# Four fused layers: first-trip order of transfers and instance norm, one wait moved, a new merge of two stages, new filler counts

## The edit

In the first trip only: SyncE issues the writes of q's parts for element 0 before the reads of the k stack (which wait for the k parts to be written); VectorE computes the instance norm right behind the split of q, ahead of the scores, and ScalarE its square root there. In all trips the waits of the first `t` phase for all maxima (`m_parts`) and for v squared (`vsq_ready`) move to the first pv product. `AMONG` is a new merge of A into B. `WARM` has new counts. By the merged orders, and leaving out the entries that have no spare bank or no TensorE phase, the fillers issued are: first A 125 before, 353 after; each middle trip 81 before, 398 after; last B 256 before, 653 after; in all 624 before, 2200 after.

```diff
-        AMONG = (... (1, ('max', 0, 0)), (2, ('exp', 1, 3)), (3, ('sums', 1)), (1, ('turn', 1, 3)), (1, ('ctx', 1, 0)),
-                 (1, ('ctx', 1, 1)), (1, ('hat', 1, 1)), (4, ('max', 2, 1)), (1, ('move', 2)), (1, ('exp', 2, 2)),
-                 (1, ('score', 3, 0)), (1, ('max', 3, 0)), ... (2, 'og'), (1, 'wo'))
+        AMONG = (... (1, ('max', 0, 0)), (3, ('turn', 1, 2)), (2, ('turn', 1, 3)), (2, ('ctx', 1, 0)), (2, ('res', 1)),
+                 (1, ('norm', 1)), (2, ('move', 2)), (1, ('query', 1)), (1, ('turn', 2, 1)), (1, ('score', 3, 0)),
+                 (1, ('turn', 2, 2)), (1, ('max', 3, 0)), ... (2, 'og'), (1, ('ln', 4)))
...
-        WARM = {"first A": {... ('s', 1, 3): 2, ('max', 1): 4, ('t', 0, 0): 8, ('t', 0, 2): 20, ('t', 0, 3): 4, ...
+        WARM = {"first A": {... ('s', 1, 0): 10, ('s', 1, 1): 7, ('s', 1, 2): 1, ('s', 1, 3): 2,
+                        ('s', 1, 4): 8, ('s', 1, 5): 4, ('s', 1, 6): 1, ('s', 1, 8): 1,
+                        ('s', 1, 9): 9, ('s', 1, 10): 5, ('s', 1, 11): 5, ('s', 1, 12): 2,
+                        ('s', 1, 13): 9, ('s', 1, 14): 3, ('s', 1, 15): 6, ('max', 1): 11,
+                        ('t', 0, 0): 10, ('t', 0, 2): 11, ('t', 0, 3): 4, ...
...
-                "B": {... ('tail', 1): 5, ('exp', 2, 0): 1, ('hat', 1, 1): 6, ('score', 3, 0): 4, ...
+                "B": {... ('exp', 1, 3): 24, ('sums', 1): 5, ('turn', 1, 3): 4,
+                        ('ctx', 1, 0): 3, ('tail', 1): 5, ('max', 2, 0): 11, ('exp', 2, 0): 20,
+                        ('res', 1): 24, ('norm', 1): 19, ('score', 2, 1): 6, ('exp', 2, 1): 22,
+                        ('hat', 1, 1): 18, ('max', 2, 1): 8, ('move', 2): 21, ('query', 1): 2,
+                        ('turn', 2, 1): 1, ('exp', 2, 2): 24, ('score', 3, 0): 1,
+                        ('exp', 2, 3): 10, ('sums', 2): 1, ...
...
 # sp_stage_a
-            sp.wait_ge(k_out, due(k_out, it, K_SLOTS * 16))
-            for i in range(NSPLIT):
-                sp.dma_start(KS[NSPLIT * D1 * i:NSPLIT * D1 * (i + 1), :, :],
-                             k_dram[i:i + NSPLIT].rearrange("s d h n -> (s d) h n")).then_inc(stack_in, 16)
+            def read_keys():
+                sp.wait_ge(k_out, due(k_out, it, K_SLOTS * 16))
+                for i in range(NSPLIT):
+                    sp.dma_start(KS[NSPLIT * D1 * i:NSPLIT * D1 * (i + 1), :, :],
+                                 k_dram[i:i + NSPLIT].rearrange("s d h n -> (s d) h n")).then_inc(stack_in, 16)
+            if it:
+                read_keys()
             yield "q"
             sp.wait_ge(qp_ready, due(qp_ready, it, 1))
             for b in range(PAIR):
                 for part in range(NSPLIT):
                     sp.dma_start(q_dram[b, part].rearrange("d h n -> h d n"),
                                  QKP[:, 0, part, b * N:(b + 1) * N]).then_inc(q_out[b], 16)
+                if it == 0 and b == 0:
+                    read_keys()
...
 # act_stage_a, phase "q" (and no longer in phase "norm" of the first trip)
+            if it == 0:
+                act.wait_ge(ivar_ready, due(ivar_ready, it, 1))
+                nc.scalar.activation(IST[:, 6, :], IST[:, 5, :], ACT.Sqrt).then_inc(istd_ready, 1)
...
 # dve_stage_a, phase "q"; moments() and unit() are the instructions of phases "norm" and "unit"
             split(0).then_inc(qp_ready, 1)
+            if it == 0:
+                moments()
+                unit()
...
 # pe_stage_a, phases "t"
                     if h == 0:
                         pe.wait_ge(maxp_in[b], due(maxp_in[b], it, 16))
-                        if b == 0:
-                            pe.wait_ge(m_parts, due(m_parts, it, PAIR))
-                            pe.wait_ge(vsq_ready, due(vsq_ready, it, 1))
...
                     if h >= G and h % G == G - 1:
                         t = h // G - 1
                         n = b * HT + t
+                        if n == 0:
+                            pe.wait_ge(m_parts, due(m_parts, it, PAIR))
+                            pe.wait_ge(vsq_ready, due(vsq_ready, it, 1))
```

More of the change, by code:

```diff
@@ L329, in four_layers @@
         assert len(set(PHASES_A)) == len(PHASES_A) and len(set(PHASES_B)) == len(PHASES_B)
[L332 to L340, removed]
+        AMONG = ((2, ('ln', 0)), (1, ('hat', 0)), (2, ('score', 0, 0)), (1, ('max', 0, 0)), (3, ('turn', 1, 2)),
+                 (2, ('turn', 1, 3)), (2, ('ctx', 1, 0)), (2, ('res', 1)), (1, ('norm', 1)), (2, ('move', 2)),
+                 (1, ('query', 1)), (1, ('turn', 2, 1)), (1, ('score', 3, 0)), (1, ('turn', 2, 2)), (1, ('max', 3, 0)),
+                 (1, ('turn', 2, 3)), (2, ('ctx', 2, 1)), (1, ('exp', 3, 2)), (1, ('turn', 3, 1)), (2, ('sums', 3)),
+                 (2, ('turn', 3, 3)), (1, ('ln', 2)), (3, ('hat', 2)), (3, ('ff', 0)), (1, ('ff', 1)), (3, ('ff', 3)),
+                 (1, ('ln', 3)), (5, 'xi'), (2, 'tx'), (1, ('mix', 0)), (4, ('mix', 1)), (6, ('mix', 2)), (1, ('mix', 3)),
+                 (3, 'td1'), (2, 'r3'), (2, ('spread', 0, 0)), (4, ('spread', 0, 1)), (2, ('spread', 1, 0)), (1, 'sum'),
+                 (1, 'g3'), (5, 'bonus'), (1, 'centre'), (1, 'gvar'), (2, 'og'), (1, ('ln', 4)))
         def order():
@@ L349, in order @@
                 x for phase in PHASES_B for x in [("B", phase)] + [("A", p) for p in after.get(phase, [])]]
-        WARM = {"first A": {'pg': 20, 'mt': 1, 'bt': 2, 'q': 6, ('s', 0, 0): 24, ('s', 0, 3): 1, ('s', 0, 5): 1,
[5 rows of a table removed]
[L357 to L362, removed]
[6 rows of a table removed]
[L369 to L374, removed]
@@ new lines, in four_layers @@
+        WARM = {"first A": {'pg': 16, 'mt': 3, 'k': 6, 'bt': 10, 'y': 1, 'q': 16, ('s', 0, 0): 11, ('s', 0, 5): 3,
[13 rows of a table added]
+                "last B": {('ln', 0): 23, ('hat', 0): 22, ('q', 0): 5, ('max', 0, 0): 18, ('exp', 0, 1): 15, ('move', 0): 4,
+                        ('exp', 0, 2): 22, ('exp', 0, 3): 17, ('kv', 1): 1, ('max', 0, 1): 23,
+                        ('turn', 0, 1): 2, ('turn', 0, 2): 8, ('sums', 0): 18, ('max', 1, 0): 11,
+                        ('ctx', 0, 0): 3, ('exp', 1, 0): 3, ('ctx', 0, 1): 2, ('exp', 1, 1): 7,
+                        ('move', 1): 12, ('exp', 1, 2): 2, ('res', 0): 1, ('norm', 0): 3,
+                        ('turn', 1, 1): 7, ('hat', 1, 0): 1, ('exp', 1, 3): 12, ('query', 0): 2,
+                        ('sums', 1): 11, ('turn', 1, 3): 4, ('score', 2, 0): 1, ('tail', 1): 8,
+                        ('max', 2, 0): 16, ('exp', 2, 0): 11, ('norm', 1): 2, ('exp', 2, 1): 11,
+                        ('hat', 1, 1): 16, ('turn', 2, 0): 1, ('max', 2, 1): 19, ('move', 2): 6,
+                        ('query', 1): 2, ('turn', 2, 1): 1, ('exp', 2, 2): 11, ('exp', 2, 3): 9,
+                        ('turn', 2, 2): 7, ('ctx', 2, 0): 7, ('sums', 2): 3, ('max', 3, 0): 7,
+                        ('turn', 2, 3): 2, ('score', 3, 1): 1, ('exp', 3, 0): 5, ('exp', 3, 1): 4,
+                        ('tail', 2): 5, ('max', 3, 1): 14, ('move', 3): 24, ('exp', 3, 2): 8,
+                        ('turn', 3, 1): 1, ('exp', 3, 3): 2, ('turn', 3, 2): 4, ('res', 2): 11,
+                        ('sums', 3): 6, ('turn', 3, 3): 5, ('tail', 3): 4, ('res', 3): 16,
+                        ('ln', 2): 9, ('hat', 2): 21, ('ff', 0): 3, 'ff2': 5, ('ln', 3): 5,
+                        ('hat', 3): 10, 'xi': 24, 'tx': 13, ('mix', 0): 7, ('mix', 1): 3,
+                        ('mix', 2): 3, 'ruk': 8, ('spread', 0, 0): 7, ('spread', 0, 1): 9,
+                        ('spread', 1, 0): 1, ('spread', 1, 1): 15, 'sum': 2, 'centre': 13,
[6 rows of a table added]
+                        ('s', 1, 10): 3, ('max', 1): 1, 'norm': 5, 'unit': 24, ('t', 0, 0): 3,
[11 rows of a table added]
+                        ('max', 0, 0): 10, ('score', 1, 0): 24, ('exp', 0, 0): 16,
+                        ('exp', 0, 1): 7, ('move', 0): 17, ('exp', 0, 2): 9, ('exp', 0, 3): 3,
+                        ('kv', 1): 10, ('max', 0, 1): 12, ('turn', 0, 0): 21, ('score', 1, 1): 19,
+                        ('turn', 0, 2): 7, ('sums', 0): 9, ('max', 1, 0): 16, ('turn', 0, 3): 3,
+                        ('ctx', 0, 0): 19, ('exp', 1, 0): 1, ('ctx', 0, 1): 13, ('exp', 1, 1): 23,
+                        ('turn', 1, 0): 6, ('tail', 0): 2, ('move', 1): 18, ('exp', 1, 2): 7,
+                        ('res', 0): 8, ('norm', 0): 13, ('turn', 1, 1): 24, ('hat', 1, 0): 1,
+                        ('turn', 1, 2): 9, ('exp', 1, 3): 24, ('sums', 1): 5, ('turn', 1, 3): 4,
+                        ('ctx', 1, 0): 3, ('tail', 1): 5, ('max', 2, 0): 11, ('exp', 2, 0): 20,
+                        ('res', 1): 24, ('norm', 1): 19, ('score', 2, 1): 6, ('exp', 2, 1): 22,
+                        ('hat', 1, 1): 18, ('max', 2, 1): 8, ('move', 2): 21, ('query', 1): 2,
+                        ('turn', 2, 1): 1, ('exp', 2, 2): 24, ('score', 3, 0): 1,
+                        ('exp', 2, 3): 10, ('sums', 2): 1, ('turn', 2, 3): 4, ('score', 3, 1): 2,
```

(42 more changed lines are left out.)

## The program it belongs to

```python
# L0: non-local block, linear attention; x is 8 x 128 x 256
x = bn(conv_w(theta(x) @ phi(ctx) @ g(ctx))) + x
# L1: 16 heads of 8 channels, 256 x 256 scores per head and element
q, k, v = Wq x + bq, Wk ctx + bk, Wv ctx + bv
attn = softmax(where(kv_mask, (q * scale)^T k, -inf))
mean, ex2 = attn v, attn (v * v);  std = sqrt(relu(ex2 - mean^2))
xn = masked_instance_norm(x, mask)          # (x - mean) / sqrt(var + eps), along the 256 columns
x = (xn * std + mean) * mask
# L2: self attention, cross attention (16 heads of 16), MLP, three layer norms
# L3: a recurrent (scan) block with token mixing, group norm, gating, and a squared-ReLU feed forward, two layer norms
```

## Where the time went without the edit

| | |
|---|---|
| time, median of 3 | 826.32 us (825.03 to 836.0) |
| profiled execution | 828.23 us; span 826.1 us |
| TensorE matmuls busy | 666.4 us (81%) |
| VectorE busy | 540.4 us (65%) |
| ScalarE busy | 352.7 us (43%) |
| mean granted TensorE clock | 0.933 |
| chain that ended last | PE 54%, DVE 30%, ACT 7%, issue 3%, DMA 3%, POOL 2% |

### Profiler output for the unedited kernel

One profiled execution on the slowest core, in us unless ns is written; L12 is line 12 of the kernel. 1 busy time (PEld: TensorE's weight loads), 2 busy tenths in 40 slices (PEclk: granted clock), 3 DMA queues, 4 the chain that ended last, 5 costly groups with the idle time before them and its releaser, 6 DMA issues.

```text
span 826.1 us, 11976 instructions
## 1 busy us (share of the span) xinstructions
PE 666.4 (81%) x4568; PEld 479.1 (58%) x4568; DVE 540.4 (65%) x1122; ACT 352.7 (43%) x955; POOL 166.7 (20%) x148
## 2 busy tenths in 40 slices
PE   6297777878899688878899688778899688887796
PEld 4133456656567466656567466556566476665575
DVE  4194358887549668897549668987549647834554
ACT  1004527444544246554634247454543247651113
POOL 5000005320033105220024005320114014501210
PEclk9757989989899899999999899999999899999989
DMA  2682016000000106000000115000000000000000
GB/s 63 155 339 77 1 55 136 7 3 1 4 1 1 35 28 136 21 3 2 2 1 8 29 47 135 1 3 3 1 1 8 1 13 1 2 1 1 0 1 13
DMA packets 15769, 27.69 MB, mean 34 GB/s; under 512 B 2893, under 2 KB 13693, under 8 KB 14333
## 3 DMA queue, kind: packets, MB, share of 16 engines
q1 hardware_dynamic: 11360, 16.80, 8.6%
q10 hardware_dynamic: 3648, 9.55, 3.2%
q0 software_dynamic: 704, 0.59, 0.3%
HBM read 21.41 MB, written 5.51 MB: 33 GB/s over the span
## 4 chain that ended last, share of the span: by engine, by line
PE 54%; DVE 30%; ACT 7%; issue 3%; DMA 3%; POOL 2%; SPq 1%; ACTq 0%; DVEq 0%
PE PB L1245 6%; PE PB L1259 5%; DVE MX L754 4%; PE PB L1370 3%; DVE AREA_B L1002 3%; PE PA L1201 3%; PE PB L1303 3%; PE PA L1088 3%; PE PB L1332 3%; PE PA L1187 2%; PE PB L1318 2%; PE PB L1340 2%; PE PB L1438 2%; DVE AREA_C L876 2%; PE PB L1448 2%
## 5 line engine op out<-in xcount | busy, mean ns | idle before, releaser
L566 ACT ACTIVATE AREA_A<-PA 128x512 f32<-128x512 f32 x128 | 70.9, 595 | 56.4 <-PE PA L1187 56.1
L754 DVE TENSOR_REDUCE MX<-PA 128x2 f32<-128x512 f32 x128 | 80.9, 680 | 20.1 <-PE PA L1161 19.5
L1088 PE MATMUL PA<-ident 128*128 128x256 bf16 x499 | 76.1, 291 | 13.5 <-DVE X L812 8.9
L1161 PE MATMUL PA<-KS,QS 96*128 96x256 bf16 x256 | 52.7, 321 | 22.9 <-DMA QS<-q_parts 15.2
L1088 PEld LDWEIGHTS PA<-ident 128*128 128x128 bf16 x499 | 49.8, 104 | 29.6 <-DVE X L812 9.9
L608 ACT ACTIVATE AREA_B<-AREA_B,NMX 128x128 f32<-128x128 f32 x128 | 49.5, 390 | 13.6 <-DVE NMX L884 13.6
L487 POOL TENSOR_TENSOR AREA_B<-AREA_B,LNT 128x512 f32<-128x512 f32 x16 | 20.2, 1269 | 171.4 <-DVE AREA_B L971 171.1
L1187 PE MATMUL PA<-QS,KS 128*128 128x256 bf16 x256 | 46.7, 294 | 8.5 <-ACT AREA_A L566 6.6
L608 ACT ACTIVATE AREA_C<-AREA_C,NMX 128x128 f32<-128x128 f32 x128 | 49.5, 390 | 4.3 <-DVE NMX L884 3.4
L1002 DVE TENSOR_TENSOR_SCAN AREA_B<-WS,AREA_B 128x256 f32<-128x256 f32 x64 | 51.0, 855 | 0.5
L1161 PEld LDWEIGHTS PA<-KS,QS 96*128 96x128 bf16 x256 | 23.0, 106 | 43.0 <-DVE MX L754 22.3
(11 more groups left out here) (270 smaller groups left out, 1510.4 us busy)
## 6 DMA issues: line engine op xcount, KB each, us to landing
KS<-k_parts SPq DMA_DIRECT2D x12, 384.0 KB
QS<-q_parts SPq DMA_DIRECT2D x24, 192.0 KB
k_parts<-AREA_A SPq DMA_DIRECT2D x20, 128.0 KB, 2.4
W<-in_w_ff_dram ACTq DMA_DIRECT2D x2, 1024.0 KB, 11.6
W<-in_w_dram ACTq DMA_DIRECT2D x1, 2048.0 KB, 16.9
q_parts<-AREA_A SPq DMA_DIRECT2D x24, 64.0 KB, 2.1
WH<-in_wh_dram ACTq DMA_DIRECT2D x1, 1536.0 KB, 6.4
CTX<-in_ctxt_dram SPq DMA_DIRECT2D x4, 256.0 KB, 2.8
```

Of the source, the lines that this page charges most:

```text
L566: nc.scalar.activation(PT[:, u % (2 * G), :, :], PA[:, u % 2, :], ACT.Exp).then_inc(t_exp, 1)
L754: v.tensor_reduce(MX[:, b, :, h], PA[:, u % 3, :].rearrange("p (q k) -> p q k", q=2), AX.X, ALU.max).then_inc(s_max, 1)
L1088: nc.tensor.matmul(to, pattern[:, 0:128], pattern, start=True, stop=True)
L1161: last = mm(PA[:, u % 3, q * N:(q + 1) * N], QS[0:K_SCORES, b, h, q * 128:(q + 1) * 128], KS[0:K_SCORES, h, b * N:(b + 1) * N], start=True ...
```

## Measured

Change in run time: +13.2%.

The changed kernel takes 937.64 us (median, 933.91 to 940.7) against 825.67 us before (four executions each): ratio 1.132, 95% interval 1.124 to 1.141. It is 112 us slower. The profiled executions have spans of 931.8 us and 826.1 us.

The account below looks back on a forecast made before the run. It took middle trips and last B as a chain alternating between TensorE (54% of the span) and VectorE (30%). Filler costs 24 + 8 + 3 = 35, less 9, less 3, sum +23 us: 849 us, between 815 and 880 us.

Parts of the forecast that it names:

- fillers cost time where they don't fall into a wait: All trips: 1576 more fillers take 173 us of TensorE against 160 us idle, fitting only if every one falls into a wait.
- their time is what costs, not their number: 64-column fillers, follow-up forecast: occupied TensorE time costs, 835 to 870 us; rival, each instruction costs, 920 us or more.
- the size of what comes through: Loss from added fillers: +8 us each middle trip, +8 us last B, +3 us first A, together 35 us.
- the 3 us predicted: First A: +3 us, because fillers stand among scores and products.
- 35 us with the idle time of the whole trip: Each middle trip: 317 more fillers are 35 us of TensorE, which is idle about 33 us of 175 us.
- the 8.8 us of fillers at the projection: Start of cross attention: about 80 fillers between projection and next scores, 8.8 us, partly hidden behind VectorE's layer norm.
- The gain of the first trip: First A: -9 us, some 6 us from moving the instance norm and 3 us from writing q's parts earlier.
- the price of the prediction: TensorE: four fillers back to back take 0.44 us.
- The gain through the clock: Whole kernel: 3 us less for a clock that dips less.
- they give nothing, as predicted: Moved waits, all trips: already over when reached, so they give nothing more.

## Afterwards

### Why the prediction had the direction right and the size wrong

The main cause of the loss is the filler matmuls, unused products that TensorE issues in its program order ahead of a phase. The change raised them from 624 to 2200. With the old counts put back and everything else kept, the kernel took 835.6 us instead of 937.6 us; with the new counts alone put into the kernel before, 936.1 us. Between the profiled executions with the old and the new counts lie 98.4 us: 66 us in the three middle trips, 29 us in the last stage B, 3 us in the first stage A. In the second middle trip 19.5 of its 24.8 us are lost between the end of self attention and the MLP.

- **That fillers cost time where they don't fall into a wait was right.** 56 of them in a row took 6.11 us, 0.109 us each, as the prediction priced them. At the start of cross attention 83 fillers came between the self-attention projection and the second half of the next scores; the scores began 10.7 us behind the start of the projection, not 1.2 us. On the page "TensorE: Matmul & The Clock Gate" of the Trainium skill, section "Step-by-step: what each phase is for", matmuls stay in program order and only weight loads are pulled ahead; this trace agrees: the scores behind the 56 fillers started behind the last of them.
- **That their time is what costs, not their number, was right.** With each filler cut from 256 to 64 columns and all 2200 kept, the kernel took 850.0 us; 56 in a row took 1.63 us, 29 ns each, instead of 6.11 us, 109 ns each. The page "TensorE: Matmul & The Clock Gate" of the Trainium skill, section "Wait — 56ns, not 53.3ns?", gives N / 2.4 GHz + about 2.5 ns from start to start for N columns at the full clock, which makes 109 ns at 256 columns and 29 ns at 64, an estimate from that page; these runs agree.
- **The step that failed is the size of what comes through.** The prediction took 8 us for each middle trip and 8 us for the last stage B, because TensorE was idle 19% of the span. Measured by the profiled executions with the old and the new counts, the middle trips lost 66.3 us in all (22 each) and the last B 28.9 us. The first A lost 3.2 us by this pair, and 8.7 us with the new counts alone in the kernel before; that the 3 us predicted come near the first of these is in part luck. An average of idle time isn't room: from the projection to the second MLP product TensorE was without a matmul for 10.2 us, 274 fillers (308 instead of 34), 29.9 us, were added there, and the stretch grew by 20.5 us. The prediction had the count and the place, but compared 35 us with the idle time of the whole trip, and let part of the 8.8 us of fillers at the projection hide behind the layer norm on VectorE. They didn't hide there, because the norm waited for them too: ahead of it in VectorE's order stand the maxima of a score that TensorE issued behind the 56 fillers. The norm began 7.1 us behind the addition that it needs, and 1.3 us behind it with the old counts.
- **The gain of the first trip, 9 us in the prediction, didn't appear.** With the first-trip changes and the moved waits alone the kernel was the same as before, ratio 1.002 (0.997 to 1.008), and its first A 1.8 us shorter in one profile, less than the 4.8 us by which this first A differed between two kernels. Writing q's parts ahead of the reads did take the 7.54 us write from the chain, but the read of the q stack then took 10.95 us instead of 4.63 us, and the scores began 2.5 us later. The instance norm left the chain between the maxima and the exponentials, and fillers that had run in its shadow took part of its place: 8 and 20 of them, 1.71 us and 2.70 us. The first 8 took 0.21 us each, twice the price of the prediction, at a granted clock of 0.51 (60 to 70 us).
- **The gain through the clock, 3 us in the prediction, isn't separated by any run.** The granted clock did rise, from 0.933 to 0.961 with the new counts; it was 0.914 with the old counts in the new merge, so the 102 us between those two are net of what the clock gave back. What goes with a lower clock is seen within one execution: with the old counts in the new merge the stretch from the second layer's output to the second MLP product took 103.6 us in the second middle trip (clock 0.97) and 108.3 us in the third (0.91), the same instructions. In the first A the fillers lifted the clock from 0.50 to 1.00 between 50 and 60 us, and nothing was gained there: before, the chain in that stretch ran mostly through VectorE's reductions, and now it runs through them too and from 56.40 us through the transfers of the maxima.
- **The new merge has no large part.** With the old counts, the new merge and the first-trip changes came out at ratio 1.006 (1.002 to 1.010). The kernel with the first-trip changes alone differs from that one by the merge only, and took 829.0 us instead of 835.6 us (medians of ten runs each; the means are 5.0 us apart, 0.6%). So the new merge costs a little rather than gains. The granted clock was lower with it too, 0.904 to 0.916 against 0.916 to 0.937; whether that is how it costs isn't shown. The moved waits were never run apart from the first-trip changes, so that they give nothing, as predicted, is not shown by itself.

### What to carry to other kernels

A filler is free only in the wait it stands in: count the idle time of the engine in that stretch, ahead of that instruction, not the idle share of the trip or the kernel. On TensorE, which here issued in order, what doesn't fit delays what follows: in the stretch around cross attention 29.9 us of fillers were added, 7.4 us of idle time went, and 20.5 us came through. What another engine does with the time doesn't have to be room either, if it waits for a result that stands behind the fillers. And when a wait is taken away, the work that was hidden in it comes onto the path: fillers set for the old wait should go with it (no run here took them out).

### What the runs showed of the hardware that was not expected

- Reading the q stack from DRAM took 4.63 us and 4.48 us on the chain when the k stack's reads were ahead of q's writes, and 10.95 to 13.62 us when the k reads came between the writes of the two elements.
- The first A is the same program in the two kernels with the first-trip changes and the old filler counts, yet it ended at 105.84 us in one and at 110.62 us in the other. In the second the q stack's read ended later, and the scores began at 45.45 us instead of 43.21 us; behind that the maxima's way through DRAM was on the chain, 5.66 us to write and 7.91 us to read. The write's median from issue to landing over the kernel before was 1.5 us, but in its first trip too it took 5.1 us, off the chain. The DMA engines were busy throughout from 50 to 60 us in both kernels (share 1.00 and 0.97). Part of the chain of the second:

```profile
58.45 5.66 DMA max_parts<-NMP
64.13 7.91 DMA QS<-max_parts
72.08 0.61 PE PA L1207 x4
```

A gain of 2 us in this part can't be told from such a difference by one profile.
